# State-space block and mixture of experts: the first and last chunk rearranged, and the expert input turned on its way in

## The edit

Five things:

- In the first chunk the convolution of two of the four channel blocks is done on VectorE, tap by tap; the step sums and the step's product with the input, the norm of chunk 1 and three of the four first scans are put into VectorE's queue beside it.
- Chunk 6's work behind its scan is moved to earlier slots by a rule in the place of a table of exceptions.
- Chunk 7's work behind its scan is taken out of the slots and written out by itself, in halves of two row tiles: the norms by bn_stats on VectorE, routing of the first half on GpSimd and of the second on VectorE, rows scattered half by half, the table of tiles made before the shared expert's products.
- The input of a tile is fetched from the SyncE queue in eight transfers of 32 x 32 blocks and one of the eight further columns, and VectorE transposes within the blocks; the transposes on TensorE and the copy on ScalarE are gone.
- The loading of the x1 rows for the last pass is issued at a later tile.

```diff
+FIRST = (2, 3)
+def by_hand(name, c):
+    return c == 0 and name in [f"cv{d}" for d in FIRST]
...
+SOONER = 20, 5
...
+LAST = ("y2", "y1", "y3", "y0", "logit0", "rank0", "logit1", "sg0", "rank1", "sg1", "sg2", "su0", "su1", "su2", "sd0", "sd1")
 def slot(table, name, c):
-    return LATE.get((name, c), table[name])
+    if c != NCH - 2 or table in (LEAD, PROJ):
+        return table[name]
+    at = table[name] if isinstance(table[name], tuple) else (table[name],)
+    at = tuple(k - max(0, (k - SOONER[0]) // SOONER[1]) for k in at)
+    return at if isinstance(table[name], tuple) else at[0]
...
+    def dve_convs(e):
+        for d in FIRST:
+            emptied(e, f"inner{d}", 0)
+        for q in range(TAPS):
+            for i, d in enumerate(FIRST):
+                to, tap = xc[0][:, d, :], w_cv[:, d, q:q + 1]
+                if q == 0:
+                    e.tensor_scalar(to, xin[:, d, 0:CH], tap, None, ALU.mult).then_inc(s_cv, 1)
+                else:
+                    e.wait_ge(s_cv, len(FIRST) * (q - 1) + i + 1)
+                    e.scalar_tensor_tensor(out=to, in0=xin[:, d, q:q + CH], scalar=tap, in1=to, op0=ALU.mult, op1=ALU.add).then_inc(s_cv, 1)
...
+    def pe_last(e):
+        e.wait_ge(s_scan, SLOTS * NCH)
+        e.wait_ge(s_y0, NCH)
+        pe_last_out(e, 0)
+        for d in (2, 1, 3, 0):
+            pe_y(e, d, CL)
+        all_emptied(e, ["y0", "y1", "y2", "y3"], CL)
+        pe_last_out(e, 1).then_inc(s_lo, 1)
+        pe_last_out(e, 2)
+        pe_last_out(e, 3).then_inc(s_lo, 1)
+        pe_last_turn(e, 0)
+        pe_last_logit(e, 0)
+        pe_last_rank(e, 0)
+        pe_last_turn(e, 1)
+        pe_last_logit(e, 1)
+        for t in range(NSI):
+            for q in range(KD):
+                pe_shared(e, f"sg{t}", w_sg, t, q, CL)
+            if t == 0:
+                pe_last_rank(e, 1)
+        for t in range(NSI):
+            for q in range(KD):
+                pe_shared(e, f"su{t}", w_su, t, q, CL)
+        for h in range(2):
+            for q in range(2):
+                pe_shared_down(e, h, q, CL)
...
+    def dve_last(e):
+        for d in (2, 1, 3, 0):
+            dve_y(e, d, CL)
...
+        dve_last_stats(e, 0, True)
+        dve_last_root(e, 0, True)
+        dve_last_x1(e, 0)
+        dve_last_stats(e, 0, False)
+        dve_last_stats(e, 1, True)
+        dve_last_root(e, 0, False)
+        dve_last_norm(e, 0)
+        dve_last_root(e, 1, True)
+        dve_last_x1(e, 1)
+        dve_last_stats(e, 1, False)
+        dve_last_index(e, 0)
+        dve_last_root(e, 1, False)
+        dve_last_norm(e, 1)
+        dve_last_place(e, 0)
+        dve_last_position(e, 0)
+        dve_last_index(e, 1)
+        last_chosen(e, 1)
+        dve_last_place(e, 1)
+        last_picked(e, 1)
+        dve_last_position(e, 1)
+        last_gates(e, 1)
...
+    def pool_last_rows(e):
+        e.wait_ge(s_sc, 16 * J * TOPK * CL)
+        e.iota(xf[:].bitcast(I32)[:, :, TOK], [[P, J]], base=CL * CH, channel_multiplier=1).then_inc(s_tk, 1)
+        last_chosen(e, 0)
+        last_picked(e, 0)
+        last_gates(e, 0)
+        pool_last_scatter(e, 0)
+        pool_last_scatter(e, 1)
...
-            if loop == 0:
-                for k in range(AHEAD_ACT):
-                    act_decay(e, 0, k)
...
+                if (loop, k) == (-1, max(DVE_AT["inner"])):
+                    dve_convs(e)
                     dve_stats_x(e, 1)
+                for m in range(ND):
+                    if (loop, k) == (-1, POOL_AT["dt"][m]):
+                        step_sum(e, 0, m)
+                        step_input(e, 0, m)
+                        if m == 0:
+                            dve_norm_x(e)
+                        else:
+                            dve_scan(e, 0, m - 1)
...
+        dve_last(e)
+        table_ends(e)
+        table_tiles(e)
+        for t in range(NSI):
+            dve_shared(e, t, CL)
...
+    def sp_fetch(e, t):
+        if t >= NX:
+            e.wait_ge(s_kx, t + 1 - NX)
+        row = e.value_load(tab[0:1, 1, t:t + 1], min_val=0, max_val=SPARE + (E - 1) * P)
+        for q in range(P // BLK):
+            for k in range(KD):
+                e.dma_start(xt[q * BLK:(q + 1) * BLK, t % NX, k * P:(k + 1) * P].rearrange("j (a i) -> j a i", i=BLK),
+                            xs_d[bass.ds(row, P), k * P + q * BLK:k * P + (q + 1) * BLK].rearrange("(a j) i -> j a i", j=BLK)).then_inc(s_in[t % NX], 16)
+        if t >= NM:
+            e.wait_ge(s_gt, t + 1 - NM)
+            e.wait_ge(s_ys, 16 * (t + 1 - NM))
+        e.dma_start(xm[:, t % NM, :], xs_d[bass.ds(row, P), DM:RW]).then_inc(s_in[t % NX], 16)
...
+    def dve_turn_in(e, t):
+        fetched(e, t)
+        if t >= 2:
+            e.wait_ge(s_gu, t - 1)
+        e.transpose(xtT[:, t % 2, :, :].rearrange("p k q -> p (k q)"), xt[:, t % NX, :]).then_inc(s_kx, 1)
...
     def pe_tiles(e):
...
-            if t + 1 < NT:
-                pe_turn_in(e, t + 1)
             if t:
                 pe_down(e, t - 1, last)
...
     def act_tiles(e):
...
-            if t + 1 < NT:
-                e.wait_ge(s_tx, t + 2)
-                if t + 1 >= 2:
-                    e.wait_ge(s_gu, t)
-                e.copy(xtT[:, (t + 1) % 2, :, :].rearrange("p k q -> p (k q)"), bX[:, 0:KD * P]).then_inc(s_kx, 1)
...
     def dve_tiles(e):
+        dve_turn_in(e, 0)
         for t in range(NT + 1):
             if t < NT:
                 dve_gate(e, t)
+            if t + 1 < NT:
+                dve_turn_in(e, t + 1)
```

More of the change, by code:

```diff
@@ L25 @@
 NCH = NTOK // CH
+CL = NCH - 1
 J = CH // P
@@ L186, in program @@
     take = places(arena_t)
-    xt = take(NX, RW)
+    xt = take(NX, DM)
     xtT = take(2, KD, P)
@@ L297, in program, with halves @@
     GROUP = [slice(0, J), slice(J, NCH * J)]
+    o = bc[(NCH - 2) % 2][:].rearrange("p j s -> p (j s)")
+    stl, mvl = o[:, 0:J * 6].rearrange("p (j s) -> p j s", s=6), o[:, J * 6:J * 8].rearrange("p (j s) -> p j s", s=2)
+    ml = [o[:, J * 8 + h * 3 * E:J * 8 + (h + 1) * 3 * E].rearrange("p (j e) -> p j e", e=E) for h in range(2)]
+    def halves(t, *shape):
+        names = "abcd"[0:len(t.shape) - 1]
+        flat = t[:].rearrange(f"p {' '.join(names)} -> p ({' '.join(names)})")
+        n = math.prod(shape)
+        dims = "klm"[0:len(shape)]
+        return [flat[:, h * n:(h + 1) * n].rearrange(f"p ({' '.join(dims)}) -> p {' '.join(dims)}", **dict(zip(dims, shape))) for h in range(2)]
+    ixl, pfl, pll = halves(ixf, TOPK, 2), halves(posf, TOPK, 2), halves(posl, TOPK, 2)
+    ohl, prl = halves(oh, TOPK, 2, E), halves(prd, TOPK, 2, E)
     def at(name, c):
@@ L511, in pe_proj, with pe_y, pe_shared @@
             i.then_inc(fullsem("bc", c), 1)
+    def pe_y(e, d, c):
+        b = f"y{d}"
+        e.wait_ge(s_y, (J - 1) * NS * (c + 1))
+        room(e, b, c)
+        for j in range(1, J):
+            i = e.transpose(at(b, c)[:, j * P:(j + 1) * P], yT[c % 2][:, j, d * P:(d + 1) * P], ident[:])
+        i.then_inc(fullsem(b, c), 1)
+    def pe_shared(e, b, w, t, q, c):
+        i0, n = SIT[t]
+        if q == 0:
+            room(e, b, c)
+        i = e.matmul(at(b, c)[0:n, :], w[:, q, i0:i0 + n], xfT[:, q, :], start=(q == 0), stop=(q == KD - 1))
+        if q == KD - 1:
+            i.then_inc(fullsem(b, c), 1)
@@ new lines, in pe_shared_down, with pe_last_out @@
+    def pe_shared_down(e, h, q, c):
+        b = f"sd{h}"
+        if q == 0:
+            room(e, b, c)
+            if h == 0:
+                all_emptied(e, ["su0", "su1", "su2"], c)
+        j = 2 * h + q
+        for t, (i0, n) in enumerate(SIT):
+            i = e.matmul(at(b, c)[:, q * DM:(q + 1) * DM], sgs[0:n, t, j * P:(j + 1) * P], w_sd[0:n, t, :],
+                         start=(t == 0), stop=(t == NSI - 1))
+        if q == 1:
+            i.then_inc(fullsem(b, c), 1)
+    def pe_last_out(e, j):
+        for kk in range(ND):
+            i = e.matmul(bA[j // 2][:, (j % 2) * DM:(j % 2 + 1) * DM], xc[CL % 2][:, kk, j * P:(j + 1) * P], w_out[:, kk, :],
+                         start=(kk == 0), stop=(kk == ND - 1))
+        return i
@@ new lines, in pe_last_turn, with pe_last_logit @@
+    def pe_last_turn(e, h):
+        e.wait_ge(s_hs, NS * NCH)
+        e.wait_ge(s_xf, J * CL + 2 * h + 2)
+        for k in range(KD):
+            for j in (2 * h, 2 * h + 1):
+                i = e.transpose(bH[k][:, j * P:(j + 1) * P], xf[:, j, k * P:(k + 1) * P], ident[:])
+        i.then_inc(s_xt, 1)
+    def pe_last_logit(e, h):
+        b = f"logit{h}"
+        room(e, b, CL)
+        e.wait_ge(s_xc, KD * (h + 1))
+        for j in (2 * h, 2 * h + 1):
+            for k in range(KD):
+                i = e.matmul(at(b, CL)[:, j * E:(j + 1) * E], xfT[:, k, j * P:(j + 1) * P], w_gt[:, k, :], start=(k == 0), stop=(k == KD - 1))
+        i.then_inc(fullsem(b, CL), 1)
@@ new lines, in pe_last_rank @@
+    def pe_last_rank(e, h):
+        b, m = f"rank{h}", ml[h].rearrange("p j e -> p (j e)")
+        e.wait_ge(s_m, CL + h + 1)
```

(151 more changed lines are left out.)

332 lines of the change are left out of this document (207 added, 125 removed).

## What the kernel has to compute

```python
# x: (4, 1024, 256) float32, so 4096 tokens; D_INNER 512, D_STATE 16, 8 experts, top 2
def _forward(x, norm_w, in_proj_w, conv_w, dt_w, dt_b, A_log, B_w, C_w, D_skip, out_proj_w):
    xn = x * jax.lax.rsqrt(jnp.mean(x * x, axis=-1, keepdims=True) + EPS) * norm_w
    x_inner, gate = jnp.split(xn @ in_proj_w, 2, axis=-1)
    x_inner = x_inner * jax.nn.silu(gate)
    xc = causal_depthwise_conv(x_inner, conv_w)          # 4 taps
    dt = jax.nn.softplus(xc @ dt_w + dt_b)
    Bm, Cm = xc @ B_w, xc @ C_w
    # h = exp(dt * A) * h + dt * Bm * xc;  y = h . Cm + D_skip * xc, along the sequence
    return ys @ out_proj_w

def _L0_ffn_ref(x, gate_w, Wg, Wu, Wd, Sg, Su, Sd):
    top_v, top_i = jax.lax.top_k(x @ gate_w, 2)
    top_p = jax.nn.softmax(top_v, axis=-1)
    # sum over the two chosen experts of top_p * (silu(x @ Wg[e]) * (x @ Wu[e])) @ Wd[e]
    shared = jax.nn.silu(x @ Sg) * (x @ Su) @ Sd
    return expert_out + shared

x = x + _layernorm(_forward(_layernorm(x), ...))
x = x + _layernorm(_L0_ffn_ref(_layernorm(x), ...))
```

## Where the time went without the edit

| | us |
|---|---|
| median of 3 runs | 1672.4 |
| profiled execution's own time | 1672.79 |
| its span | 1671.2 |
| TensorE busy | 1490.7 (89%) |
| VectorE busy | 1329.3 (80%) |
| GpSimd busy | 1037.5 (62%) |
| ScalarE busy | 1026.2 (61%) |
| first scan starts | 72.2 |
| last scan starts | 1016.6 |
| first expert matmul starts | 1081.7 |

### One profiled run, no edit

The page is one execution under the profiler, slowest core; times in us unless marked ns, Lnnn a source line. Parts: engine busy times, 40 slices in busy tenths (PEclk is TensorE's granted clock), DMA queues, the critical chain, the costliest instruction groups (busy, mean ns, idle before and its releaser), DMA issues.

```text
span 1671.2 us, 23917 instructions
## 1 busy us (share of the span) xinstructions
PE 1490.7 (89%) x6642; PEld 991.6 (59%) x6642; DVE 1329.3 (80%) x2297; ACT 1026.2 (61%) x2140; POOL 1037.5 (62%) x1183
## 2 busy tenths in 40 slices
PE   6788799999999999999998677798999999999990
PEld 3354555655655655656656555476777777777760
DVE  4399999999999899999899994276666666676765
ACT  3567678679678678688686665254445454454544
POOL 0678779889889899899799884322222222323224
PEclk9999899999999999999999879799999999999995
DMA  6111112211221221211213734314222222222226
GB/s 205 39 51 39 51 57 67 85 58 40 88 63 46 73 62 54 80 52 55 67 52 114 221 104 158 130 27 133 33 36 36 36 36 36 36 36 36 36 32 206
DMA packets 88031, 119.90 MB, mean 72 GB/s; under 512 B 11168, under 2 KB 62208, under 8 KB 87904
## 3 DMA queue, kind: packets, MB, share of 16 engines
q1 hardware_dynamic: 66976, 86.61, 16.8%
q0 software_dynamic: 16704, 27.57, 8.4%
q10 hardware_dynamic: 4224, 4.19, 0.7%
HBM read 84.72 MB, written 33.10 MB: 71 GB/s over the span
## 4 chain that ended last, share of the span: by engine, by line
PE 40%; DVE 10%; POOL 9%; issue 9%; ACT 5%; DMA 1%; DVEq 0%; POOLq 0%; ACTq 0%; SPq 0%
PE A L1272 11%; PE bA L1241 10%; PE bH L1241 10%; POOL arena L1032 6%; DVE arena L870 5%; DVE arena_t L887 2%; PE bH L603 2%; PE A L484 1%; ACT bA L766 1%; PE A L566 1%; PE A L1263 1%; PE A L533 1%; DMA sum_scratch<-arena_t 1%; PE A L474 1%; POOL expert_in_scratch L1020 1%
## 5 line engine op out<-in xcount | busy, mean ns | idle before, releaser
L1032 POOL TENSOR_TENSOR arena<-arena 128x512 f32<-128x512 f32 x512 | 644.8, 1275 | 96.8 <-DVE arena L870 95.7
L766 ACT ACTIVATE bA<-arena,a_neg 128x512 f32<-128x512 f32 x512 | 350.5, 690 | 192.5 <-DVE arena L870 191.2
L603 PEld LDWEIGHTS bH<-ident,arena 128*128 128x128 f32 x2048 | 248.8, 145 | 285.1 <-issue 123.3
L603 PE MATMUL bH<-ident,arena 128*128 128x128 f32 x2048 | 324.7, 285 | 70.9 <-DVE arena L870 53.6
L870 DVE TENSOR_TENSOR_SCAN arena<-bA,arena 128x512 f32<-128x512 f32 x256 | 305.4, 1210 | 49.0 <-ACT bA L766 32.4
L870 DVE TENSOR_TENSOR_SCAN arena<-bA,hl,arena 128x512 f32<-128x512 f32 x256 | 321.2, 1270 | 2.5 <-ACT bA L766 2.1
L1305 ACT COPY hT<-arena_t 32x160 f32<-32x160 f32 x568 | 182.5, 321 | 77.0 <-DVE arena_t L1289 71.2
L1295 DVE STREAM_TRANSPOSE hT<-arena_t 32x192 f32<-32x192 f32 x568 | 206.1, 363 | 6.6
L1400 POOL DMA_INDIRECT sum_scratch<-arena_t x71 | 113.6, 1599 | 148.4 <-issue 120.7
L1272 PE MATMUL A<-arena,hT 128*128 x852 | 198.4, 383 | 2.1 <-DVE hT L1295 2.1
L1394 POOL DMA_DIRECT2D arena_t<-expert_in_scratch x71 | 40.8, 575 | 256.7 <-issue 256.7
(11 more groups left out here) (194 smaller groups left out, 2019.9 us busy)
## 6 DMA issues: line engine op xcount, KB each, us to landing
arena<-b_scratch SPq DMA_DIRECT2D x128, 256.0 KB, 3.2
arena_t<-expert_in_scratch POOLq DMA_DIRECT2D x71, 132.0 KB, 2.4
arena<-in_L_ffn_Wg_dram SPq DMA_DIRECT2D x8, 704.0 KB, 5.8
arena<-in_L_ffn_Wu_dram SPq DMA_DIRECT2D x8, 704.0 KB, 7.4
arena<-in_L_ffn_Wd_dram SPq DMA_DIRECT2D x8, 640.0 KB, 8.3
arena_x<-in_L_attn_x_dram SPq DMA_DIRECT2D x9, 512.0 KB, 5.0
arena<-in_L_attn_x_dram SPq DMA_DIRECT2D x8, 512.0 KB, 5.0
x_scratch<-arena_x SPq DMA_DIRECT2D x8, 512.0 KB, 3.2
```

Source lines behind the costliest of these rows:

```text
L603: i = e.transpose(bH[g % NH][:, q * P:(q + 1) * P], hh[:, (n - 1) % 2, q, d * P:(d + 1) * P], ident[:])
L766: e.activation(bA[g % NA][:], dt[c % 2][:, d, :], ACT.Exp, scale=a_neg[:, d, n:n + 1]).then_inc(s_a, 1)
L1032: e.tensor_tensor(bb[:, k % NB, :], u[c % 2][:, d, :], br[:, n % NR, :], ALU.mult).then_inc(s_bb, 1)
```

## Measured

Run time went down by 1.5%.

The changed kernel took 1646.3 us (median of 4 runs, 1644.59 to 1648.62) against 1671.5 us before (median of 4 runs, 1670.17 to 1673.68). The ratio is 0.985, with a 95% interval from 0.984 to 0.986: 25 us less, inside the range of 1611 to 1662 us, and 17 us above the 1629 us predicted. The profiled execution took 1648.62 us with a span of 1646.9 us.

The account below looks back on a forecast made before the run. It took VectorE to bound the scan stage, one chain the seam and TensorE the tile loop. 1672.4 - 10 - 2 - 18 - 16 = 1626 us, moved up to 1629 for the seam; range 1611 to 1662 us.

Parts of the forecast that it names:

- lead-in: Up to the first scans: half of TensorE's convolution matmuls go, 7 us, and first scans wait less, 3 us; 10 us gained.
- scan stage: VectorE bounds it and keeps its scans; 2 us gained at its end, where shared-expert matmuls no longer pile up.
- seam: Last chunk, from y transposes to first expert matmul: 59 us becomes 41, a gain of 18 us.
- tile loop: TensorE has no idle time there; its two input transposes go, 71 x 0.22 = 16 us gained.
- The condition that the fetch keeps up: Tile loop: nine transfers from SyncE's queue at 0.51 us an issue take 4.6 us a tile, under the 7.4 pitch.
- The slow case of 1741 us: Tile loop: nine 0.89 us issues and a register load make 9.0 us a tile; slower by over 0.2% had chance 0.15.

## Review

### Why the prediction was right in sign and 17 us too low

The lead-in is the stretch up to the 17th scan, the scan stage goes from there to the last scan, the seam from the last scan to the first expert matmul; the pitch is the time from one tile to the next.

**The main cause: the tile loop, 22.9 us of the 24.3.** The change fetches the rows of a tile in 32 x 32 blocks, so that VectorE can turn them, and TensorE's two transposes go. Between the third and the last of 71 tiles the kernel needed 520.9 us before and 498.0 after: 15.1 us less by the missing transposes, which was forecast, and 7.8 us less by a stall that is gone, which was not. With this part alone put back (the x1 rows loaded after tile 8 again, as before), the kernel took 1665.3 us against 1646.3 with the whole change and 1671.7 before.

**The pitch was foreseen.** The prediction took 0.22 us a tile for the transposes, from the chain of waits, 16 us in all; the pitch fell from 7.545 to 7.323 us, 15.1 us over 68 tiles. It read the right number, the piece on the chain (0.22), and not the busy time of the two transposes. (It wrote 7.4 us for the pitch to come, where its own rows add up to 7.33.) The condition that the fetch keeps up held: a tile's nine transfers and its register take SyncE 5.1 us from start to start. The slow case of 1741 us took 0.89 us a transfer from a load of 512 pieces of 64 bytes. A block transfer has 128 pieces of 128 bytes, and its own issue was 0.317 us at the median of 568; what made the 0.89 us is open. VectorE had room for the 0.45 us of its transpose: between 1200 and 1400 us it was busy for 151.9 us, against 138.9 before, and TensorE for all 200. The Trainium skill, in "VectorE: DVE Perf Modes", The three transpose paths, says that VectorE transposes only within blocks of 32 x 32. The kernel is built for that, with eight transfers that place the blocks; no run here tries a larger block. The trace shows the whole 128x256 input turned in one instruction of 446 ns.

**A stall of 7.8 us was missed.** The prediction said that TensorE had no idle time in the loop. The pieces it read lie at 1301 to 1304 us, where that is true, and from 1200 to 1600 us TensorE waits for nothing; between 1153 and 1165 us it does. Before, eight transfers of x1 rows, 4 MB for the last pass, were issued at once after tile 8. Behind them one scatter took 7.39 us and then, in the same GpSimd queue, a fetch 5.25 us, and TensorE waited:

```profile
1151.06 7.39 DMA sum_scratch<-arena_t
...
1159.76 5.25 DMA arena_t<-expert_in_scratch
...
1165.06 0.69 PE A L1263 x2
1165.74 5.12 PE A L1272 x12
```

Its two waits for fetches there come to 4.4 us. Behind the longer, of 4.0 us, the granted clock was 0.50 from 1165 to 1170 us, and the 12 down matmuls took 5.12 us in the place of 2.59. With the transposes and the gate behind them that is 3.2 us more: a part of the stall was the lower clock, and not the wait.

With nothing changed in the kernel before but that the eight transfers are spread over the loop, TensorE's wait on the fetch was gone and the time was 1665.8 us against 1672.0. The changed kernel still sends the burst at once, from 1139.7 us on in the place of 1148.2. Its scatters are slowed as well (7.7 and 6.9 us from issue to landing), and SyncE issues no fetch between 1139.6 and 1149.2 us. Yet its view of waits names no wait of TensorE in the loop. So the burst is no lighter, and the loop bears it. Three things differ: the fetches no longer queue behind the scatters, they run about three tiles ahead, and the burst stands behind the fetch of tile 12, which is a later tile but an earlier moment. Which of them carries it was not tried alone.

**The seam: 6.6 us instead of 18, the largest miss.** The prediction counted from the y transposes to the first expert matmul, 59 us before, and put down 41 for after, with padding rows, scatters and first fetch as a floor "near that". By the same marks it is 50.7 us (1027.3 to 1078.0). The chain through SyncE was not a floor but the limit, and it was not added up. From the start of the last scan to SyncE's first register load for the padding it is 39.7 us, against 45.9 before. From there to the first expert matmul it is 18.8 us, against 19.2 before: in this part nearly nothing was won. And most of the 6.6 us is not won by the halves: with the rule for chunk 6 taken away, so that 5.4 us of chunk 6's matmuls stand behind the last scan, the stretch from the last scan to the first expert matmul was 63.5 us, against 65.1 before. By these single executions the norms, routing and scatters in halves and the table put ahead won 1.6 us together, less than this mark scatters.

What sets the end is SyncE. It loads eight registers and issues eight padding transfers in 8.20 us, waits for them to land, and only then fetches the first tile, which takes nine issues (5.1 us) instead of one; in all 1059.2 to 1077.4 us. TensorE's last shared-expert matmul was done at 1072.0. With the first tiles fetched ahead of the padding the first expert matmul came 52.4 us behind the start of the last scan instead of 58.5, and the kernel took 1641.6 us, 4.7 less. (Of the 6.1 us, 2 can be scatter: with the same seam and six matmuls put into the lead-in the stretch was 56.4 us.) TensorE's idle time ahead of the first tile also had a price: the first gate took 5.06 us, with a granted clock of 0.50, the lower of the two levels, from 1078 to 1083 us, against 2.63 where the wait was 2.06 us. The up matmuls behind it took 2.96 us in the place of 2.37. These 3.0 us are more than the 2.0 that the third tile's mark shows lost; the missing transposes win some of it back.

**The lead-in: 3.3 us instead of 10.** The first scan did come 12.7 us sooner, more than forecast, but the prediction took the gain of the first scan for the gain of the stage. Before, the first six scans ran back to back, 1.1 us apart. After, the first three stand 3.44 us apart, as each waits for its own step, so that the lead is down to 7.6 us at the fifth scan. At the sixth VectorE waited 3.96 us for a decay, and the lead was 3.5 us; it was 3.3 at the 17th. The sixth scan on VectorE, and the copy that ScalarE made ahead of its decay:

```profile
74.33 1.22 DVE L1215 TENSOR_TENSOR_SCAN arena<-bA,arena 128x512 f32<-128x512 f32 x1 [3.96 <-ACT bA L923]
```

```profile
73.12 0.59 ACT L757 COPY arena<-A 128x512 f32<-128x512 f32 x1 [4.78 <-PE A L504]
73.61 0.70 ACT L923 ACTIVATE bA<-arena,a_neg 128x512 f32<-128x512 f32 x1
```

In ScalarE's order that decay stands behind a copy of chunk 1's gate, the copy waited for gate matmuls, and these ran at about half speed, 6.71 us for eight, after TensorE had idled 4.34 us; the granted clock was 0.69 and 0.63 in the two stretches of 5 us there. With six matmuls of no use put into the idle time they took 3.60 us, the granted clock stayed at 1.00, and the 17th scan came 2.5 us sooner than in the changed kernel, 1.2 to 2.6 us sooner than in the five kernels with the same lead-in and no filler. So the clock explains 1.2 to 2.6 us of the 9.4 lost between the first and the 17th scan. The kernel before paid it too (4.64 us idle, then 5.51 us for its eight gate matmuls), but its scans did not wait for that. That ScalarE's order, with the decay behind the copy, explains the rest of the wait is an argument and was not tried.

**The scan stage: 6.2 us lost instead of 2 won.** The rule that moves chunk 6's later work to earlier slots makes the last 32 scans 4.6 us longer (59.7 us from the 33rd scan of chunk 7 to the last, 55.1 before). With the rule alone taken away the last scan started 5.0 us sooner, the first expert matmul at the same time, and the kernel took 1648.0 us: the loss was real and was paid back at the seam. With the rule away those 32 scans took 55.1 us again. The other 1.6 us are spread over seven chunks and have not been traced; this stretch (17th scan to 33rd scan of chunk 7) took 863.5 to 864.9 us in the six changed kernels that were traced and 863.3 and 864.0 us in the kernel before and the same with the x1 rows spread, so a good part of it can be scatter.

The sum of the terms was 10 + 2 + 18 + 16 = 46 us; the trace has 3.3 - 6.2 + 6.6 - 2.0 + 22.9 - 0.4 = 24.3 (each figure rounded). The term read as a piece of the chain held; those argued from busy times or engine loads did not. It was in part luck that the sum came as near as it did: the lead-in, the scan stage and the seam gave 3.3 - 6.2 + 6.6 = 3.7 us where 30 were forecast, and 7.8 us that nobody had forecast made up for some of it. Without them the time would have been about 1654 us, an estimate from 1646.3 and 7.8, still in the range.

### What to carry to other kernels

In a loop that one engine fills, the chain's piece times the number of passes is the gain, provided every other queue stays under the pitch; but look at the whole loop for the one stretch where it is not full, since a burst of loads for a later stage may sit there. At a seam, write down each queue's own serial work from the last input it needs to its last output, and count issues and register loads as work. Starting a stage sooner helps only as far as the in-order queues of every engine in it let the second and third steps follow.

### What the runs showed of the hardware

- Pieces of 128 bytes did not bound the loop. Between 1200 and 1400 us the hardware queue moved 35,199 packets, most of them of 128 bytes, in 14.9% of 16 engines' time: 0.149 x 16 x 200 us / 35,199 = 13.5 ns a packet. They were not free: all transfers together kept the 16 engines busy for 31% of that time, against 22% before, with about the same bytes (38 and 36 GB/s).

```profile
DMA packets 39225, 7.60 MB, mean 38 GB/s; under 512 B 35639, under 2 KB 39202, under 8 KB 39202
...
q0 software_dynamic: 4003, 3.65, 16.0%
q1 hardware_dynamic: 35199, 3.69, 14.9%
```

- The accumulating scatter beside them hardly noticed: 3.9 us from issue to landing against 3.8 before. In the burst of x1 rows, in contrast, one took 7.4 us before and one 7.7 after.
- A transfer with its row from a register costs SyncE about 1.1 us from start to start (the first of the eight padding transfers starts at 1060.17 us, the last at 1068.04), twice the 0.53 of one that shares the register of its neighbours (4.27 us for eight). The transfer's own issue is 0.33 us in the one and 0.32 in the other. Before, the eight x1 transfers of 512 KB, queued at once and with no register, took 0.38 us for the first and 1.85 for the last.
- Idle TensorE time was paid for again. 4.34 us idle were followed by eight matmuls that took 6.71 us (5.15 to 5.37 in four other executions), against 3.60 with the time filled. 5.99 us idle were followed by a gate that took 2.4 us more than at full clock, and 4.04 us idle, in the loop before, by 12 down matmuls that took 2.5 us more.
